# Attention on one core: the row sums accumulated by transfers from GpSimd instead of adds on VectorE

## What was changed

The adds leave VectorE. For each unit GpSimd now issues one transfer of 128 x 1024 float32 from `prob` to `total`: a plain copy for the first unit of a half and an accumulating one for the seven others. Each accumulating transfer waits for the landing of the one before. Before each transfer GpSimd executes a multiplication of one column, into `turn`. The waits of ScalarE, TensorE and SyncE for the sums now count landings.

```diff
+        turn = sb("turn", [P128, 2])
...
-                pe.wait_ge(sum_done, 7 * (H + 1))
+                pe.wait_ge(summed, 16 * ST * (H + 1))
...
-                    act.wait_ge(sum_done, 7 * H - 7 + max(t, 1))
+                    act.wait_ge(summed, 16 * (g - ST + 1))
...
-            def add_unit(P, i):
-
-                H, tile = 2 * P + i // ST, i % ST
-                dve.wait_ge(exp_done, P * UNITS + i + 1)
-                if tile > 1 or not at_start(H):
-                    dve.wait_ge(sum_done, 7 * H + tile - 1)
-                if tile == 1 and not (isinstance(H, int) and H < 2):
-                    dve.wait_ge(total_done, H - 1)
-                acc = total[:, i // ST]
-                nc.vector.tensor_tensor(acc, prob[:, 0] if tile == 1 else acc, prob[:, tile], ALU.add).then_inc(sum_done, 1)
...
-                    if o > 0:
-                        add_unit(P, i)
...
+            def add_unit(P, i):
+
+                g, t = P * UNITS + i, i % ST
+                H = 2 * P + i // ST
+                pool.wait_ge(exp_done, g + 1)
+                if t == 0:
+                    if not (isinstance(H, int) and H < 2):
+                        pool.wait_ge(total_done, H - 1)
+                    nc.gpsimd.tensor_tensor(turn[:, i % 2:i % 2 + 1], one[:], one[:], ALU.mult)
+                    nc.gpsimd.dma_start(total[:, i // ST], prob[:, t]).then_inc(summed, 16)
+                else:
+                    pool.wait_ge(summed, 16 * g)
+                    nc.gpsimd.tensor_tensor(turn[:, i % 2:i % 2 + 1], one[:], one[:], ALU.mult)
+                    nc.gpsimd.dma_start(total[:, i // ST], prob[:, t], accum_op=ALU.add).then_inc(summed, 16)
...
                     if i + 1 < UNITS:
+                        add_unit(P, i + 1)
                         p_lo_unit(P, i + 1)
                     elif m + 1 < PAIRS or has_next:
+                        add_unit(P + 1, 0)
                         p_lo_unit(P + 1, 0)
```

More of the change, by code:

```diff
@@ L185, in build @@
         mcopy_done = sem("mcopy_done")
-        sum_done = sem("sum_done")
         kq_lo_done = sem("kq_lo_done")
@@ L213, in build @@
         m_in = sem("m_in")
+        summed = sem("summed")
         r_out = sem("r_out")
@@ L441, in _ @@
             sp.wait_ge(p_lo_done, PAIRS * N_IMG * UNITS - 4)
-            sp.wait_ge(sum_done, 7 * (2 * PAIRS * N_IMG - 1) + 1)
+            sp.wait_ge(summed, 16 * (ST * (2 * PAIRS * N_IMG - 1) + 1))
             for m in range(KT):
@@ L1132, in _ @@
             root(0)
+            add_unit(0, 0)
             p_lo_unit(0, 0)
```

## What the kernel has to compute

```python
h = _group_norm(x, norm_w, norm_b)                       # (16, 512, 32, 32), 32 groups
qkv = jnp.einsum('nchw,oc->nohw', h, qkv_w) + qkv_b[None, :, None, None]
q, k, v = jnp.split(qkv, 3, axis=1)                      # each (16, 8, 64, 1024)
attn = jnp.einsum('nhds,nhdt->nhst', q, k) * 64 ** -0.5
attn = jax.nn.softmax(attn, axis=-1)
out = jnp.einsum('nhst,nhdt->nhds', attn, v)
out = jnp.einsum('nchw,oc->nohw', out.reshape(N, Cc, H, W), proj_w) + proj_b[None, :, None, None]
return out + x
```

## Baseline

| | |
|---|---|
| median of three runs | 4929.41 us |
| the profiled execution, its own time | 4934.88 us |
| its span | 4933.1 us |
| TensorE (PE) busy | 4491.9 us, 91% |
| VectorE (DVE) busy | 3499.3 us, 71% |
| ScalarE (ACT) busy | 2694.9 us, 55% |
| GpSimd (POOL) busy | 3250.4 us, 66% |
| mean granted clock of TensorE | 0.952 |
| moved by DMA | 301.54 MB, 61 GB/s on average |

### Profiler output for the unedited kernel

One profiled execution on the slowest core, in us unless ns is written; L12 is line 12 of the kernel. 1 busy time (PEld: TensorE's weight loads), 2 busy tenths in 40 slices (PEclk: granted clock), 3 DMA queues, 4 the chain that ended last, 5 costly groups with the idle time before them and its releaser, 6 DMA issues.

```text
span 4933.1 us, 71880 instructions
## 1 busy us (share of the span) xinstructions
PE 4491.9 (91%) x23360; PEld 3135.7 (64%) x23360; DVE 3499.3 (71%) x3640; ACT 2694.9 (55%) x2961; POOL 3250.4 (66%) x1366
## 2 busy tenths in 40 slices
PE   6899999999998998999989999899999999899996
PEld 4666666666666666666666666666666666666674
DVE  6876868667686776767767677676766868677663
ACT  3565555555555555555555555555555555555553
POOL 2676766766667676676766767676676766766664
PEclk8999999999999999999999999999999999999998
DMA  3111121121211212111111211212111121111111
GB/s 125 58 44 61 52 72 59 53 67 46 75 58 49 70 56 69 54 59 65 54 63 56 68 54 57 70 56 72 50 61 61 52 72 59 52 67 55 51 52 71
DMA packets 153567, 301.54 MB, mean 61 GB/s; under 512 B 48592, under 2 KB 58064, under 8 KB 153168
## 3 DMA queue, kind: packets, MB, share of 16 engines
q1 hardware_dynamic: 153168, 296.49, 17.9%
HBM read 253.37 MB, written 42.47 MB: 60 GB/s over the span
## 4 chain that ended last, share of the span: by engine, by line
PE 61%; issue 14%; POOL 10%; DVE 10%; ACT 3%; SPq 1%; DMA 1%; DVEq 0%; POOLq 0%; ACTq 0%
PE ps_f L475 20%; PE ps_s L577 16%; PE ps_o L605 15%; POOL p_lo L1096 6%; PE ps_f L553 4%; PE ps_x L590 3%; DVE total L865 3%; DVE x_max L838 2%; POOL a_lo L1115 2%; SPq L324 1%; POOL h_lo L1101 1%; ACT prob L712 1%; ACT p_hi L719 1%; DVE gdev L936 1%; PE ps_f L538 1%
## 5 line engine op out<-in xcount | busy, mean ns | idle before, releaser
L1096 POOL TENSOR_TENSOR p_lo<-prob,p_hi 128x1024 fp32r<-128x1024 f32 x1024 | 2702.8, 2642 | 1442.2 <-ACT p_hi L719 1431.6
L712 ACT ACTIVATE prob<-ps_s 128x1024 f32<-128x1024 f32 x1024 | 1050.9, 1026 | 2006.2 <-PE ps_s L577 1949.3
L838 DVE TENSOR_REDUCE x_max<-ps_x 128x2 f32<-128x1024 f32 x1024 | 1253.7, 1224 | 1235.6 <-PE ps_x L590 1229.9
L475 PE MATMUL ps_f<-h_hi,w_ring 128*128 128x512 f32 x3024 | 1171.6, 428 | 44.9 <-DVE V L878 30.3
L865 DVE TENSOR_TENSOR total<-total,prob 128x1024 f32<-128x1024 f32 x768 | 1175.4, 1530 | 21.8 <-ACT prob L712 21.1
L719 ACT CAST p_hi<-prob 128x1024 fp32r<-128x1024 f32 x1024 | 1076.1, 1051 | 37.6
L577 PE MATMUL ps_s<-QK 64*128 64x512 f32 x6144 | 1021.7, 438 | 51.5 <-issue 46.2
L605 PE MATMUL ps_o<-p_hi,V 128*128 128x512 f32 x2048 | 856.0, 418 | 212.9 <-POOL p_lo L1096 203.6
L605 PE MATMUL ps_o<-p_lo,V 128*128 128x512 f32 x2048 | 831.1, 406 | 0.0
L577 PEld LDWEIGHTS ps_s<-QK 64*128 64x128 f32 x6144 | 515.4, 191 | 483.9 <-issue 424.9
L475 PEld LDWEIGHTS ps_f<-h_hi,w_ring 128*128 128x128 f32 x3024 | 584.4, 193 | 328.3 <-issue 185.5
(11 more groups left out here) (110 smaller groups left out, 3306.7 us busy)
## 6 DMA issues: line engine op xcount, KB each, us to landing
w_ring<-w_scr SPq DMA_DIRECT2D x251, 512.0 KB, 3.5
x_t<-x SPq DMA_DIRECT2D x64, 512.0 KB, 4.6
R<-r_scr SPq DMA_DIRECT2D x256, 128.0 KB, 2.9
res<-x SPq DMA_DIRECT2D x120, 256.0 KB, 3.0
out<-res SPq DMA_DIRECT2D x120, 256.0 KB, 2.2
m_row<-m_T SPq DMA_DIRECT2D x1024, 0.5 KB, 1.7
x<-x SPq DMA_DIRECT2D x17, 512.0 KB, 4.4
U<-x SPq DMA_DIRECT2D x16, 512.0 KB, 3.2
```

Of the source, the lines that this page charges most:

```text
L475: last = nc.tensor.matmul(bank, w(wh, k), mov[:, k, cols], start=(k == 0 and j == 0), stop=(k == KT - 1 and j == 2))
L712: nc.scalar.activation(prob[:, t], ps_s[:], ACT.Exp).then_inc(exp_done, 1)
L838: nc.vector.tensor_reduce(x_max[:, :, tile, th], ps_x[:], AX, ALU.max).then_inc(xmax_done, 1)
L1096: nc.gpsimd.tensor_tensor(p_lo[:, i % 2], prob[:, i % ST], p_hi[:, i % 2].bitcast(fp32), ALU.subtract).then_inc(p_lo_done, 1)
```

## Timing with the edit

The kernel now needs 15.6% more time.

| | before | after |
|---|---|---|
| median | 4927.15 us (4918.74 to 4949.51, 4 runs) | 5695.56 us (5687.41 to 5721.56, 4 runs) |
| span of the profiled execution | 4933.1 us | 5719.7 us |
| TensorE busy | 4491.9 us, 91% | 4735.7 us, 83% |
| VectorE busy | 3499.3 us | 2134.3 us |
| mean granted clock | 0.952 | 0.933 |

The changed kernel takes 1.156 times as long, 95% interval 1.1507 to 1.1614: about 770 us more, 0.75 us for each of the 1024 units.

A forecast was written before the change was run, and what follows sets the result against it. TensorE was taken to bound the kernel (4491.9 of 4933.1 us busy), with the change adding a serial chain on GpSimd: 6 x 5.6 + 2 x 4.8 = 43.2 us per half against 38.5, x128 = 5530 us, range 4850 to 6500.

The forecast's parts named there:

- The chain sets the period: GpSimd's accumulating transfers: a period can't be shorter than small operation + issue + landing, 5.6 us, for six of eight intervals.
- An accumulation of 512 KB lands in about 5 us: GpSimd's transfers: a plain 512 KB lands in 3.1 to 3.5 us; reading the destination adds an estimated 1.6 us.
- GpSimd's own work, 2.4 us of p_lo and 0.5 of the rest, fits into the period and the issue hides: GpSimd's queue: p_lo and the rest fit into 5.6 us; with landings under 4 us the issue hides behind ScalarE's 1.05 us p_hi.
- The adds are off the bound, so removing them gives little; some 90 us: VectorE: taking off 768 adds of 1530 ns and 128 more gives little by itself; the faster p_lo returns some 90 us.
- TensorE idles for p_lo, some 457 us of it: TensorE: about 457 us of its idle time ends with GpSimd's p_lo, 253.8 + 203.6.
- 1.44 us of slack before a p_lo: GpSimd: 1.44 us before a p_lo, mostly waiting for ScalarE's p_hi; once used up, delays reach the end.
- Most of p_lo's excess over 2332 ns goes with the adds: GpSimd's p_lo: 2642 ns on average, 2332 at best; most of the difference should go with VectorE's adds.
- The other side, 4840 us if an accumulation lands in under 4 us: GpSimd's chain hides in the 4.8 us period and the faster p_lo returns some 90 us; faster by over 0.5% 0.17.

## Afterwards

### Why the prediction was right, and where its steps missed

The variants compared here with the kernel before and the changed one leave the row sums out, but for the one with p_lo put ahead of the wait. The small operation is the multiplication of one column ahead of each transfer.

The main cause of the measured outcome is the serial chain: each accumulating transfer waits on GpSimd for the landing of the one before, and a cycle of landing, small operation and issue (5.52 us from accumulation to accumulation) is longer than the 4.8 us in which the kernel did a unit before. GpSimd waited 1191 us for landings. With two accumulators, so that each transfer waits for the landing two units back and everything else is as in the change but for 128 accumulations that become copies, the kernel took 4981 us instead of 5696, although the landings themselves were slower (median 5.2 us against 4.9); its wait for landings was 90 us.

- **The chain sets the period; forecast 5.6 us, time 5530 us.** Right, with some luck in the terms. Measured were 5.52 us for an accumulation behind another and 3.14 + 6.66 = 9.8 us for the two intervals about the copy, where 9.6 were forecast. The half comes to 42.9 us against 43.2. The 5.6 us were 5 for the landing and 0.6 for small operation and descriptors. A landing is counted from the issue on and so holds the descriptors; where the next accumulation waited for it, its issue came a median of 0.24 us later (mean 0.31), while some landings took up to 10.3 us and raised their mean to 5.2. And of the 896 accumulations 599 waited for a landing; the others were held by GpSimd's own work and waits. The sum also left out the 13 turns of the loop, with one interval of some 15 us each instead of about 6.7, so 13 x 8.5 = 111 us, and the stretches before the first issue and after the last (124 us of the span of 5719.7): 128 x 42.9 + 111 + 124 = 5726 us, against that span.
- **An accumulation of 512 KB lands in about 5 us, because it reads its destination as well.** The size was right: 4.5 us at best and 4.8 in the median. With the accumulations made plain copies and the waits kept, the transfers landed in a median of 3.2 us and the kernel took 4922 us. The time on the DMA engines agrees with the reason given: 47.2% of 5719.7 us over 1024 transfers is 2.64 us each, against 28.1% of 4919.9, 1.35 us, for plain copies, where the prediction took 1.6; with one copy in eight this makes (8 x 2.64 - 1.35) / 7 = 2.8 us for an accumulation, about double. The reading of the destination itself was not isolated. By the Trainium skill (DMA: Bandwidth & Descriptors, section "Anatomy of one DMA — SWDGE (gpsimd) path") a transfer from GpSimd takes about 2.0 us and its bytes over 436 GB/s, an estimate of 3.2 us for 512 KB. The plain copies agree with it, and the accumulations are 1.6 us above.
- **GpSimd's own work, 2.4 us of p_lo and 0.5 of the rest, fits into the period and the issue hides.** Right only while the landing rules. Where GpSimd also forms the remainder of the next image's input, p_lo, that and the issue make an interval of 5.43 us without any wait. With the transfers cut to two columns, same count, same issues of about 0.9 to 1.0 us, the kernel took 4922 us; with neither adds nor transfers it took 4672. So the small operations, the issues and the short landings cost 250 us once nothing longer covers them.
- **The adds are off the bound, so removing them gives little; some 90 us.** This is the step that failed, and the 90 us had no sum behind them. Leaving the adds out and putting nothing in their place gave 253 us (4672 against 4925). With VectorE given reductions of the same length over one operand in the adds' place, nearly all of that stayed: 4719 us beside a kernel before of 4940. The adds cost by holding up GpSimd, and being held up by it: p_lo went from a mean of 2642 ns to 2399 without them, and an add had a median of 1217 ns but 1530 in the mean. An add reads two operands from SBUF and writes 1024 columns, the reduction reads one and writes two; which of the two differences matters the runs do not part. The Trainium skill (SBUF — State Buffer, section "Who interferes with whom") states that a VectorE instruction with two SBUF inputs contends with a GpSimd instruction that reads SBUF and that one with at most one such input, outside the modes that take two ports, doesn't; the two runs agree with it, 4940 and 4719 us.
- **TensorE idles for p_lo, some 457 us of it.** This took the weight loads' 253.8 and the matmuls' 203.6 us together, but the two overlap: TensorE's matmuls idled 4933.1 - 4491.9 = 441 us in all, 203.6 of them for p_lo. (The 1.44 us of slack before a p_lo is 1442.2 / 1024 = 1.41 as well.) So the prediction looked for the adds' cost in p_lo alone. Without the adds the matmuls' wait for p_lo fell only to 160.2 us, while their waits for VectorE's `V` and `QK`, 58.8 and 36.3 us before, went to nothing and 0.2 us: late results of VectorE held TensorE too. In all TensorE idled 174 us less and was busy 95 us less, at a granted clock of 0.970 against 0.952; what of the time the clock is, no run isolates.
- **Most of p_lo's excess over 2332 ns goes with the adds.** Right: a mean of 2399 ns without them. In the changed kernel its records have a mean of 2719 ns, but they overlap those of the issues by some 0.3 us, and with plain copies, whose issues are shorter, the mean is 2400.
- **The other side, 4840 us if an accumulation lands in under 4 us.** The condition was right and the time too low: with landings of 2.3 us (two columns) or 3.2 us (plain copies) the kernel came to 4922 us both times, the same as before. What the adds' removal gave, 253 us, the small operations and issues took back.

So the change is three terms in a row: 253 us gained from VectorE's adds, 250 us paid for GpSimd's issues, and 773 us for the bytes and the chain, of which 714 go when the wait reaches two units back instead of one. The order in GpSimd's queue is a part of those: with p_lo put ahead of the wait the kernel still took 5568 us. The granted clock also fell, from 0.952 to 0.933 in the mean, while TensorE idled more; 0.931 was granted in the 5568 us run and 0.955 in the 4981 us run. No run isolates what of the time that is, and the chain does not pass through TensorE where a landing ends the wait.

### What to carry to other kernels

A chain of dependent transfers has a period of landing + wait + issue, and it is to be held against the period of the loop before anything is said of freed engines or free DMA bandwidth; if it is longer, a second accumulator removes the wait without making one transfer faster (shown here without the addition of the two, and without buffers that keep a half's sums until they are read). An engine that is not the bound can still be worth freeing, if it and another engine hold each other up and the bound waits for results of either: look at the minimum, median and mean of the other engine's instructions, and try the same length of work with one operand. Work given to GpSimd's queue isn't free because bytes move elsewhere: each issue stands in the queue ahead of whatever follows.

### What the runs showed of the hardware that was not expected

The issue of a transfer on GpSimd takes 576 ns in the median for a plain copy and 890 ns for an accumulating one, and the second doesn't get shorter when only 2 columns of each partition are moved. Transfers of 512 KB from GpSimd slow the plain loads that run beside them, whatever their kind: a 512 KB block of weights landed in a median of 3.5 us before, in 4.5 us beside plain copies, in 4.6 us beside the accumulations of the changed kernel and in 5.4 us with two accumulators, but in 3.5 us beside accumulations of two columns. TensorE's matmuls hardly waited for these blocks in the changed kernel (2.6 us in all). A copy issued while an accumulation was still under way landed in a median of 5.7 us, against 2.9 at best.
